# Picked rows by indirect DMA instead of a one-hot gather, and two kinds of layer 0 copies moved from VectorE to ScalarE

**Profile.** One profiled execution on the slowest core, in us unless ns is written; L12 is line 12 of the kernel. 1 busy time (PEld: TensorE's weight loads), 2 busy tenths in 40 slices (PEclk: granted clock), 3 DMA queues, 4 the chain that ended last, 5 costly groups with the idle time before them and its releaser, 6 DMA issues.

```text
span 1538.6 us, 24271 instructions
## 1 busy us (share of the span) xinstructions
PE 1424.1 (93%) x9052; PEld 939.6 (61%) x9052; DVE 1193.0 (78%) x2068; ACT 555.7 (36%) x1230; POOL 778.4 (51%) x543
## 2 busy tenths in 40 slices
PE   4699899989999899999999899999999899998987
PEld 1587356665577456775577556774567555774465
DVE  7955787887778888787878888788878878878743
ACT  2311215631175214542165313642165312650164
POOL 1333465635755365636665365636655457543622
PEclk9699999999999999999999999999999999999999
DMA  9530202102021301202021300303021110200000
GB/s 318 186 90 1 76 1 55 43 22 62 1 56 43 82 1 28 71 8 76 1 56 43 82 1 1 97 1 82 1 56 42 51 32 1 72 19 7 0 1 8
DMA packets 35783, 72.12 MB, mean 47 GB/s; under 512 B 5858, under 2 KB 19379, under 8 KB 34003
## 3 DMA queue, kind: packets, MB, share of 16 engines
q1 hardware_dynamic: 33056, 61.93, 14.4%
q10 hardware_dynamic: 2610, 8.63, 1.5%
HBM read 59.60 MB, written 10.94 MB: 46 GB/s over the span
## 4 chain that ended last, share of the span: by engine, by line
PE 76%; DVE 15%; ACT 4%; issue 3%; POOL 1%; ACTq 1%; DMA 0%; SPq 0%; DVEq 0%; POOLq 0%
PE bank L1251 25%; PE bank L1289 8%; PE bank L1297 7%; PE bank L1312 7%; PE bank L1138 4%; DVE yg L1777 3%; PE bank L1265 3%; PE bank L1106 3%; PE bank L1083 2%; DVE vb L1512 2%; PE bank L1209 2%; PE bank L1189 2%; PE bank L1145 2%; PE bank L1200 2%; DVE nmax L1755 1%
## 5 line engine op out<-in xcount | busy, mean ns | idle before, releaser
L1251 PE MATMUL bank<-wqkv_s,x2T 128*128 128x512 f32 x960 | 454.0, 600 | 2.9 <-DVE yg L1735 2.9
L1735 DVE TENSOR_TENSOR yg<-bank,sg 128x512 f32<-128x512 f32 x336 | 225.0, 685 | 85.9 <-PE bank L1251 55.4
L1251 PEld LDWEIGHTS bank<-wqkv_s,x2T 128*128 128x128 f32 x960 | 172.2, 193 | 159.1 <-issue 142.8
L1755 DVE TENSOR_REDUCE nmax<-bank 128x1 f32<-128x512 f32 x256 | 169.4, 678 | 93.0 <-PE bank L1289 93.0
L969 ACT ACTIVATE pr<-bank,nmax 128x512 f32<-128x512 f32 x256 | 176.2, 688 | 84.1 <-DVE nmax L1755 82.5
L777 POOL TENSOR_TENSOR vv<-vv,yg 128x512 f32<-128x512 f32 x88 | 117.4, 1334 | 152.3 <-DVE yg L1735 142.9
L860 ACT ACTIVATE pt<-bank 128x512 f32<-128x512 f32 x256 | 153.1, 598 | 113.2 <-PE bank L1297 111.3
L1297 PE MATMUL bank<-ident,pr 128*128 128x128 f32 x1024 | 165.9, 285 | 5.3 <-ACT pr L969 3.7
L1297 PEld LDWEIGHTS bank<-ident,pr 128*128 128x128 f32 x1024 | 109.3, 141 | 76.0 <-issue 55.0
L1289 PE MATMUL bank<-kT,qT 64*128 64x256 f32 x1024 | 145.9, 403 | 5.5 <-ACT pr L969 3.0
L705 POOL TENSOR_TENSOR lp<-lp,aa 128x512 f32<-128x512 f32 x40 | 51.6, 1308 | 189.4 <-ACT lp L869 189.4
(11 more groups left out here) (256 smaller groups left out, 2331.9 us busy)
## 6 DMA issues: line engine op xcount, KB each, us to landing
vb<-v_scratch SPq DMA_DIRECT2D x32, 512.0 KB, 4.8
rb<-r_scratch SPq DMA_DIRECT2D x32, 512.0 KB, 6.7
rb<-pos_scratch SPq DMA_DIRECT2D x8, 1024.0 KB, 4.7
wqkv_s<-in_wqkv_dram ACTq DMA_DIRECT2D x1, 3840.0 KB, 13.9
xn<-xn_scratch SPq DMA_DIRECT2D x8, 256.0 KB, 5.3
xr<-in_x_dram SPq DMA_DIRECT2D x8, 256.0 KB, 2.9
v_scratch<-vb SPq DMA_DIRECT2D x8, 256.0 KB, 2.7
r_scratch<-rb SPq DMA_DIRECT2D x8, 256.0 KB, 2.0
```

The source lines that it names most:

```text
L1251: pe.matmul(bk[:, :], x2T[:, t * P:(t + 1) * P], wqkv_s[:, kind, e, :], start=True, stop=True)\
L1735: dve.tensor_tensor(gated(c).rearrange("p (h d) -> p h d", h=H), YB.bank(f"y{c}")[:, :].rearrange("p (h d) -> p h d", h=H), g5[:, t, 1 if ...
L1755: dve.tensor_reduce(nmax[:, a:a + 1], YB.bank(f"s{a}")[:, :], X, ALU.max, negate=True)\
```

**Old kernel.**

| | before |
|---|---|
| median of 3 runs | 1538.88 us (1538.28 to 1540.51) |
| profiled execution: own time, span | 1540.44 us, 1538.6 us |
| mean granted TensorE clock | 0.982 of full speed |
| TensorE matmuls busy | 1424.1 us (93%), 9052 instructions |
| VectorE busy | 1193.0 us (78%), 2068 instructions |
| ScalarE busy | 555.7 us (36%), 1230 instructions |
| GpSimd busy | 778.4 us (51%), 543 instructions |
| chain that ended last | TensorE 76%, VectorE 15%, ScalarE 4%, issue 3%, GpSimd 1% |

**Task.**

```python
q_logits = einsum('bnd,gd->bgn', x, w_qr)          # x: layer-normed rows
q_top, q_idx = top_k(q_logits, 128)
q_scores = sigmoid(q_top)[..., None]
queries = x[bidx, q_idx]
kv_top, kv_idx = top_k(einsum('bnd,gd->bgn', x, w_kvr), 64)
key_values = x[bidx, kv_idx]
...                                                # 8 heads of 64, a null key and value
v = v * sigmoid(kv_top)
o = softmax(q k^T / 8) v  ->  w_out  ->  * q_scores
summed = zeros_like(x).at[b2, flat_idx].add(flat_o)
counts = zeros(...).at[b2, flat_idx].add(1.0)
out = where(counts > 0, summed / clip(counts, 1e-5), null_token)
```

**Modification.** The rounds of top-8 also record the index of each maximum. The indices are transposed on TensorE and the batch's first row is added to them, so that they number rows of a DRAM tensor that now has one row for each token. In each batch GpSimd issues six indirect DMAs of 128 rows (four for queries, two for two groups' keys each), and TensorE transposes the six tiles. The scatter matrix `selT` is built from the indices instead of a broadcast load of the positions; the counts are made once in the prologue. The copies `se` and `vwe` out of PSUM go to ScalarE. The slot tables and the counts of filler matmuls differ too.

```diff
             def p_round(k):
-                dve.max(top8[rows], lgw[rows])
+                dve.max(top8[rows], lgw[rows])
+                dve.max_index(slot[rows, 8 * k:8 * k + 8], top8[rows], lgw[rows])
                 dve.match_replace(lgw[rows], top8[rows], lgw[rows], PICKED)
             def p_picked():                                   # VectorE
-                dve.tensor_scalar(msk, lgw, PICKED, None, ALU.is_le)
-                dve.tensor_tensor_scan(cum, onesr, msk, 0.0, ALU.mult, ALU.add)
-                dve.tensor_tensor(cum, cum, msk, ALU.mult)
-                ...                                           # positions copied out of PSUM twice
+                dve.tensor_copy(tok[0:32, :], slot[0:32, :])
+                dve.tensor_copy(tok[32:64, 0:NK], slot[32:64, 0:NK])
+                dve.tensor_scalar(msk, lgw, PICKED, None, ALU.is_le)
+                dve.wait_ge(p_posT, 1)
+                dve.tensor_tensor(row_q, LG[:, 128:160], base_q, ALU.add)
+                ...                                           # row_k, at_q, cnt, nz, rcnt of all batches
+            def l0_gath():                                    # GpSimd
+                b = now[0]
+                if b == 0:
+                    gp.wait_ge(p_wr, 16 * B)
+                    gp.wait_ge(p_pos, 2)
+                else:
+                    gp.wait_ge(*RB.filled("gk", 1))
+                for g in range(G + G // 2):
+                    rows = row_q[:, b, g:g + 1] if g < G else row_k[:, b, g - G:g - G + 1]
+                    gp.indirect_dma_start(xg[:, g, :], None, xn_d[:, :],
+                        bass.IndirectOffsetOnAxis(ap=rows, axis=0)).then_inc(ld_xg, 16)
-            def gather(n, u, w):                              # TensorE
-                for t in range(NT):
-                    mm = pe.matmul(bk[:, 0:G * w], xn[:, t, :], sel[:, t * G * w:(t + 1) * G * w],
-                                   start=(t == 0), stop=(t == NT - 1))
             def l0_gq():
-                gather(2, "gq", NQ)
+                pe.wait_ge(ld_xg, at(ld_xg) + 16 * (G + G // 2))
+                for g in range(G):
+                    mm = pe.transpose(bk[:, g * NQ:(g + 1) * NQ], xg[:, g, :], ident[:, :])
             def l0_gk():
-                gather(3, "gk", NK)
+                for g in range(G // 2):
+                    mm = pe.transpose(bk[:, g * P:(g + 1) * P], xg[:, G + g, :], ident[:, :])
-            def selection(k, w, tiles):                       # VectorE: one-hot of the positions
-                dve.tensor_tensor(sel[...], iota1[...], posT[...], ALU.is_equal)
             def l0_selT():
-                dve.tensor_scalar(selT[:, :, :], selT[:, :, :], iotac[:, 0:1], None, ALU.is_equal)
+                for g in range(G):
+                    dve.tensor_scalar(selT[:, g, :], iota[:, :], at_q[:, now[0], g:g + 1], None, ALU.is_equal)
-            def l0_se(g):                                     # VectorE
-                dve.tensor_copy(sel[:, g * H * NK:(g + 1) * H * NK], RB.bank(f"s{g}")[:, :])
-            def l0_vwe(g):
-                dve.tensor_scalar(vw[:, g % 2, :, :], RB.bank(f"vw{g}"), smt[:, n:n + 1], None, ALU.mult)
+            def l0_se(g):                                     # ScalarE
+                copy(f"s{g}", RB, sel[:, g * H * NK:(g + 1) * H * NK], RB.bank(f"s{g}")[:, :])
+            def l0_vwe(g):
+                copy(f"vw{g}", RB, vw[:, g % 2, :, :], RB.bank(f"vw{g}")[:, :], smt[:, n:n + 1])
```

In the first batch's fixed order on TensorE, the fillers change thus:

```diff
-        p.fold.6 p.fold.7 p.scan_weights gq wsum.0 p.spare.17 gk wsum.1 small ax.0 p.spare.6 s.0 ax.1
-        p.spare.6 s.1 ax.2 wsum.2 s.2 ax.3 p.spare.6 s.3 wsum.3 p.spare.108 ptn ...
+        p.fold.6 p.fold.7 p.scan_weights p.spare.24 gq gk wsum.0 small ax.0 wsum.1 s.0 ax.1 p.spare.6 s.1
+        ax.2 p.spare.6 s.2 ax.3 wsum.2 s.3 p.spare.21 wsum.3 p.spare.85 ptn ...
```

More of the change, by code:

```diff
@@ L7 @@
 I32 = mybir.dt.int32
+U32 = mybir.dt.uint32
 ALU = mybir.AluOpType
@@ L49 @@
 PLAN = {
-    "SP": ((-127, "load"), (0, "loadx vre wsum.0 wsum.1 wsum.3 kwe")),
-    "ACT": ((-4, "tanh lerp"), (1, "vre lerp2 kwe ge gqe gke smalle"), (15, "axe.0 axe.1"), (45, "axe.2"),
[15 rows of a table removed]
+    "SP": ((0, "loadx vre wsum.0 kwe wsum.1"),),
+    "ACT": ((-4, "tanh"), (1, "lerp vre lerp2 kwe ge gqe gke"), (15, "smalle"), (27, "axe.0 se.0 axe.1"),
[14 rows of a table added]
 }
@@ L155, in l0_slots @@
 def l0_slots():
-    early = [(-0.2, ("load",)), (-0.1, ("dd",)), (0.9, ("tanh",)), (1.0, ("lerp",)), (1.1, ("vr",)), (1.2, ("vre",))]
-    a = [[("lerp2",)], [("kw",)], [("kwe",)], [("g",)], [("ge",)], [("selq", 0)], [("selq", 1)], [("gq",)], [("gqe",)],
+    early = [(-0.1, ("dd",)), (0.9, ("tanh",)), (1.0, ("lerp",)), (1.1, ("vr",)), (1.2, ("vre",))]
+    a = [[("lerp2",)], [("kw",)], [("kwe",)], [("g",)], [("ge",)], [("gath",)], [("gq",)], [("gqe",)],
          [("gk",)], [("gke",)], [("small",)], [("smalle",), ("ax", 0)]]
     for g in range(G):
-        a.append([("axe", g)] + ([("se", g - 1)] if g else []))
-        a.append([("s", g)] + ([("ax", g + 1)] if g + 1 < G else []))
-    a += [[("se", G - 1)], [("soft", 0)], [("soft", 1)], [("shift", 0)], [("shift", 1)], [("exp",)], [("sums", 0)],
+        a.append([("axe", g)])
+        a.append([("s", g), ("se", g)] + ([("ax", g + 1)] if g + 1 < G else []))
+    a += [[("soft", 0)], [("soft", 1)], [("shift", 0)], [("shift", 1)], [("exp",)], [("sums", 0)],
           [("sums", 1)], [("norm",)], [], [("ptn",)], [("ptne",), ("pt", 0)], [("pte", 0), ("vw", 0)]]
@@ L275, in sem @@
             return ctx.enter_context(nc.semaphore(name))
[L278 removed]
+        xn_d = nc.dram_tensor("xn_scratch", (B * T, D), F32, kind="Internal").ap()
         xT_d = nc.dram_tensor("xT_scratch", (B + 1, P, T), F32, kind="Internal").ap()
[L280 to L281 removed]
         v_d = nc.dram_tensor("v_scratch", (D, T), F32, kind="Internal").ap()
@@ L290, in layers @@
         ident = sb("ident", [P, P])
-        iota1 = sb("iota1", [P, P])
-        iotac = sb("iotac", [P, 1])
+        iota = sb("iota", [P, T])
+        at_q = sb("at_q", [P, B, G])
+        row_q = sb("row_q", [P, B, G], U32)
+        row_k = sb("row_k", [P, B, G // 2], U32)
+        base_q = sb("base_q", [P, B, G])
         ddw_s = sb("ddw_s", [P, D])
@@ L316, in layers @@
         xr = sb("xr", [P, NT, D])
-        xn = sb("xn", [P, NT, D])
+        xg = sb("xg", [P, G + G // 2, D])
         xTp = sb("xTp", [P, T + 1])
@@ L349, in layers @@
         wa = sb("wa", [P, NT * AH])
[L350 to L353, removed]
+        cnt = sb("cnt", [P, B, NT])
+        rcnt = sb("rcnt", [P, B, NT])
+        nz = sb("nz", [P, B, NT])
         x1 = sb("x1", [P, NT, D])
@@ L406, in layers @@
         p_fill = ssem("p_fill"); p_act = ssem("p_act"); p_dve = ssem("p_dve")
-        p_top = ssem("p_top"); p_pos = ssem("p_pos"); p_posT = ssem("p_posT"); p_zero = ssem("p_zero")
+        p_top = ssem("p_top"); p_pos = ssem("p_pos"); p_posT = ssem("p_posT"); p_cnt = ssem("p_cnt"); p_zero = ssem("p_zero")
         p_blk = ssem("p_blk"); p_log_ = ssem("p_log"); p_st = ssem("p_st"); p_ldk = ssem("p_ldk"); p_ldv = ssem("p_ldv")
         p_ld2 = ssem("p_ld2"); p_ldm = ssem("p_ldm")
-        ld_x = ssem("ld_x", 16); ld_xn = ssem("ld_xn", 16); next_xT = ssem("next_xT", 16)
-        ld_posT = ssem("ld_posT", 16); ld_pos = ssem("ld_pos", 16)
+        ld_x = ssem("ld_x", 16); ld_xg = ssem("ld_xg", 16 * (G + G // 2)); next_xT = ssem("next_xT", 16)
         dif_ready = ssem("dif_ready", 1); th_done = ssem("th_done", 1); e_done = ssem("e_done", 1)
@@ L421, in layers @@
         ot_done = ssem("ot_done", NPAIR)
-        sel_ready = ssem("sel_ready", 3); selT_ready = ssem("selT_ready", 1)
+        selT_ready = ssem("selT_ready", 1)
         smt_done = ssem("smt_done", 1); sig_ready = ssem("sig_ready", 1)
@@ L425, in layers @@
         gn = ssem("gn", 5 + NEWTON); sq_done = ssem("sq_done", 1); gnp = ssem("gnp", 2); y_ready = ssem("y_ready", 1)
-        cnt_s = ssem("cnt_s", 5); base_s = ssem("base_s", 2); x0_new = ssem("x0_new", 1); x1_new = ssem("x1_new", 1)
+        base_s = ssem("base_s", 2); x0_new = ssem("x0_new", 1); x1_new = ssem("x1_new", 1)
         wins_ready = ssem("wins_ready", 1); ln_s = ssem("ln_s", 4 + NEWTON)
@@ L447, in layers @@
         for g in range(G):
-            r_units += [(f"ax{g}", "act"), (f"s{g}", "dve")]
+            r_units += [(f"ax{g}", "act"), (f"s{g}", "act")]
         r_units += [("ptn", "act")]
         for g in range(G):
-            r_units += [(f"pt{g}", "act"), (f"vw{g}", "dve"), (f"o{g}", "act")]
+            r_units += [(f"pt{g}", "act"), (f"vw{g}", "act"), (f"o{g}", "act")]
         r_units += [("scat", "dve"), ("xT", "act"), ("gates", "dve")]
@@ L520, in layers @@
         wr_pad = beat[:, 0:B * 64].rearrange("p (b n) -> p b n", b=B)
-        lgw, msk, onesr = (pt[0:64, k, :, :].rearrange("p a b -> p (a b)") for k in range(3))
-        cum = oo[0:64, 0, :]
+        lgw, msk = (pt[0:64, k, :, :].rearrange("p a b -> p (a b)") for k in range(2))
```

(151 more changed lines are left out.)

32 lines of the change are left out of this document (2 added, 30 removed), and 51 rows, old and new, of tables (FIRST, PLAN).

**Predicted.** The prediction took TensorE to bound the steady batches. From 1539 us it took 32 us off over seven batches and added 4 us for the first batch, giving 1511 us, range 1499 to 1524.

**Outcome.** New time over old: 0.9935, so faster.

| | before | after |
|---|---|---|
| median | 1538.58 us (1537.74 to 1540.51, 5 runs) | 1530.09 us (1525.36 to 1531.85, 5 runs) |
| ratio after to before | | 0.9935, 95% interval 0.9918 to 0.9951 |
| profiled execution, span | 1540.44, 1538.6 us | 1525.95, 1524.1 us |
| TensorE, VectorE busy | 1424.1, 1193.0 us | 1388.5, 1178.7 us |
| ScalarE, GpSimd busy | 555.7, 778.4 us | 585.7, 818.6 us |

The kernel became 8.5 us faster, under a third of the 28 us that were forecast, and outside the range. The two profiled executions, which the rest of this text compares, lie 14.5 us apart: the one before is the slowest of its five, the one after is the second quickest. The three slower ones after the change took 1530.1 to 1531.9 us, at a mean granted clock of 0.972 to 0.975 against its 0.979; the quickest, 1525.4 us, had 0.975 too, so the clock does not account for all of that spread.

The account below looks back on a forecast made before the run.

Parts of the forecast that it names:

- the gather that left TensorE's stream: Steady batches, TensorE: one-hot gather of 5.56 us a batch replaced by six transposes of about 0.97 us, 4.6 us less.
- seven batches: The batches whose layer 0 lies under layer 1: 4.6 us less TensorE work in each, 32 us off in all.
- What leaves TensorE's stream counts nearly in full, and VectorE does not bound the batch.: Steady batches: TensorE bounds the time, so its 4.6 us a batch count; work taken off VectorE is counted as nothing.
- The first batch pays 4 us.: First batch: index search adds 11.7 us over 16 rounds; scan, product and gather work go; about 4 us lost.
- the scan, the product and the gather: First batch, after the rounds: scan of 3.24 us, product of 0.7 us and 4.6 us of gather work come off.
- The gathers on GpSimd cost nothing.: Row gathers on GpSimd: issued long before their rows are wanted, GpSimd busy 100.5 of 185 us, so no cost.
- The forecast's way to a slower kernel: Six gathers delay GpSimd's layer 1 additions, VectorE and TensorE wait, some 6 us a batch, near 1555 us; slower: 0.05.
- The moved copies count for nothing, or cost a little.: Copies moved to ScalarE: VectorE's relief counted as nothing; they could give a little back in the attention stage.

**Why the prediction was right in direction and wrong in size.**

The kernel took 1530.1 us where 1511 were forecast. The main cause of the gain is the gather that left TensorE's stream: 5.24 us a batch became 0.66 us of transposes, 4.6 us less, as forecast. This is read from the traces; no run put the gather alone back. Against it stands the index search, 12.6 us once. The forecast was missed in two places: seven batches gave only 22.9 us in the profiled executions, where 32 us were forecast, and the stretch ahead of them lost 10.6 us, where 4 us were. Another 2.2 us came off behind them. That makes 14.5 us between the two profiled executions; the medians, 8.5 us apart, show 6.0 us less, and no run places these. Point by point:

- **"What leaves TensorE's stream counts nearly in full, and VectorE does not bound the batch."** This step failed. The batch fell by 3.4 us at the full clock, and not by 4.6. At the end of layer 1's projection chunks TensorE lost 2.1 us of every batch, most of it in waits of 1.3 and 0.4 us for VectorE, whose second pair of scans the new tables put just there: two scans take 4.48 us beside a GpSimd product and 2.3 us without one. With those scans replaced by operations on 8 columns, which took 2.4 us together, the waits vanished, the chunk stage went from 62.3 back to 60.4 us, and the batch from 171.8 to 169.7 us; the kernel's median was 1514.0 us. A mere other slot is no cure: with scans, products and sums in their former slots the kernel took 1555.1 us, as TensorE then waited for GpSimd's additions (1.4 us a batch) and for ScalarE (2.4 us). VectorE was busy 146.7 of 185 us, which read as slack; it has none at the end of the chunks now that TensorE runs up to 4.6 us ahead and the scans are held there. Which of the two counts for more was not separated. The other stages of the batch, in their new order, became 0.9 us shorter.
- **The first batch pays 4 us.** The mechanism was right, the size too small. From one maximum to the next a round grew from 1.49 to 2.28 us, 0.79 us and not 0.73, since the index search loads the eight values again (0.08 us) ahead of its own 0.675: 12.6 us and not 11.7. Without the search the kernel took 1512.2 us, 17.9 below the changed one, and the first batch ended 11.2 us sooner. Most of the miss had no term in the forecast. 4.1 us came before the rounds, as the logits were copied out of PSUM at 42.0 instead of 37.9 us: the granted clock from 20 to 40 us was 0.66 in one profile and 0.91 in the other, and ScalarE's weight DMAs ahead of it took 10.8 us to issue instead of 9.0. How much of this the change makes is open: all six profiles with the changed prologue have the logits ready late, at 40.9 to 42.6 us, but so has the kernel before with only the copies moved, at 40.8 us. Another 2.1 us went into a few small VectorE operations between the rounds (3.6 instead of 1.5 us), two of which ran beside a GpSimd operation and took 1.25 and 1.28 us instead of about 0.2; in four other profiles with the search this did not happen. From the last round to the end of the batch the changed kernel took 8.3 us less, where the scan, the product and the gather were to give 8.5. That this came out is in part luck: other profiles with the same first batch gave 5.5 to 8.6 us, and with the copies alone moved, the gather still there, the same stretch was already 2.8 us shorter.
- **The gathers on GpSimd cost nothing.** Right in the seven batches. The forecast's way to a slower kernel had them hold GpSimd for several us each; they held it 0.94 us each, 5.9 us a batch. With plain DMAs from SyncE in their place the kernel took 1531.3 us, against 1530.1, and the batch 171.95 us against 171.89. In the first batch they ran from 86.2 to 95.2 us, beside the weight folding, and TensorE turned their rows from 98.7 us on without a wait; no run took them away there.
- **The moved copies count for nothing, or cost a little.** Wrong. Alone, in the old tables, they made the kernel 13.8 us slower (1552.7 us); two other ScalarE copies took later slots with them there. In the changed kernel, back on VectorE, they made it 31.5 us slower (1561.6 us); 21.7 us lie in the seven batches by the profiles. So in the placements tried the two halves of the change need each other and the new tables. What each slot of the tables is worth was not taken apart.
- **The clock.** The forecast had no term for it. Of the 22.9 us, 5.9 lie in the first of the seven batches (178.0 to 172.1 us) and 17.0 in the six others. Six times 3.4 us would be 20.4; but the six batches exceed the shortest one of their kernel by 7.4 us in all after the change and by 4.1 us before, and nearly all of that is in batches with a lower granted clock (up to 3.7 us in one). This differs from run to run: the undisturbed length came six times out of seven in the kernel without the index search.

**What to carry to other kernels.**

When an engine that is busy 96% of a batch loses work, look at the engines that feed it in the stretch where it now arrives sooner, not at their mean busy share: here VectorE, busy 79% on average, was waited for, and 4.6 us became 3.4. The same operation moved to another engine may cost or save depending on the slots around it, so a static order has to be laid anew for each such change, and judged with it. Price an added step of a serial loop by all the instructions that the operation makes, and look for what waits on that loop.

**What the runs showed of the hardware.**

A VectorE instruction with SBUF operands can be held until a GpSimd instruction ends. An operation on 8 columns of SBUF took 2.31 us when it started 0.5 us behind a GpSimd product of 1024 columns, and ended with it; elsewhere it took 0.16 us. A scan took 3.37 instead of 1.19 us at the same place, the same 2.2 us more, so it was held and not slowed. The gating of the chunks, a product that reads one operand from PSUM, took 0.69 us whether GpSimd ran or not. The scans over the whole changed kernel (ns min/median/max):

```profile
L1487 DVE TENSOR_TENSOR_SCAN vb<-dec,vb x64: 1191/1394/3369, 87.2 to 1326.9; 128x512 f32<-128x512 f32 x64
```

The Trainium skill, "SBUF — State Buffer", section "SBUF: two separate sides", says that VectorE and GpSimd share a pair of ports under an exclusive lock, held for a whole instruction, and names VectorE operations in a two-port mode, or with two SBUF inputs beside a GpSimd operation that reads SBUF, as those that take it. By that rule the loser's extra time is what is left of the other's instruction, whatever its own size; this trace agrees, with 2.31 us for 8 columns and 3.37 us for 512 beside a product of 2.80 us.

An indirect DMA of 128 rows of 512 bytes took 0.94 us of GpSimd in most cases, and up to 1.93 us in the first batch, where VectorE's scans ran beside it.

TensorE's granted clock fell to half, 1.2 of 2.4 GHz, also in stretches where the engine had been busy without a gap. After the change, in the second of the seven batches (stretch in us, length, then PE, PEld, DVE, ACT, POOL busy, granted clock, DMA share, GB/s):

```profile
360.00:370.00 10.00, 10.00 (x38) 5.31 (x37) 7.41 (x12) 1.51 (x4) 6.87 (x6) 1.00 0.22 50
370.00:380.00 10.00, 10.00 (x53) 7.52 (x52) 5.29 (x7) 1.28 (x4) 5.54 (x4) 0.72 0.01 2
374.00:381.00 7.00, 7.00 (x25) 5.13 (x24) 4.44 (x5) 0.00 (x0) 1.82 (x1) 0.53 0.00 1
```

TensorE was busy 10.00 of the 10 us from 360 to 370 us, at the full clock, and all through the fall; from 374 to 381 us the granted clock was 0.53. That batch took 175.5 us instead of 171.8.
